# Routed experts of 16 slots: two experts per quadrant of 32 output rows, and a slot matrix from one comparison

### What is the reference?

```python
logits = x2d @ wg                              # x2d: layernorm of x, [128, 256]
gates = softmax(logits); idx = argmax(gates)   # top-1 expert of each token
mask = one_hot(idx, E)
loc = cumsum(mask, axis=0) - 1                 # place of the token in its expert's queue
mask = mask * (loc < C)
gate_s = sum(gates * mask, axis=-1)
loc_oh = one_hot(sum(loc * mask, axis=-1), C)
combine = (gate_s[:, None] * mask)[:, :, None] * loc_oh[:, None, :]
dispatched = einsum('sec,sm->ecm', combine > 0, x2d)
h = relu(einsum('ecm,emh->ech', dispatched, w1))   # w1: [8, 256, 1024]
eo = einsum('ech,ehm->ecm', h, w2)                 # w2: [8, 1024, 256]
x = x + einsum('sec,ecm->sm', combine, eo)
```

### What does the change do?

The slot matrix has 128 columns, 8 experts of 16. The counting matrix has 1024 subtracted on its diagonal, so that the count of a token in its own expert's column carries that bias, and one comparison with biased slot numbers yields the slot matrix; the mask is a comparison with the index, and four steps of VectorE between the count and the slot matrix go. The gathered tokens and the turned hidden rows are written into zero-padded tiles (`xd_z`, `hid_z`, cleared on GpSimd): for the even expert of a pair the 32 stationary columns hold its 16 slots and then zeros, for the odd one zeros and then its slots, and both accumulate into one quadrant. There is one group of 128 rows. The up projection runs in three column blocks (512, 256, 256); the 8 transposes go to four banks of two, each evicted by two instructions. The second expert weights are loaded as eight transfers of two experts by half of the hidden rows. Idle matmuls in the routing go from 3 and 4 to 2 and 1.

```diff
-CONST = {..., "causal": P, "slot": E * EW}
+CONST = {..., "causal": P, "slot": E * C, "experts": E, "count": P}
+        "slot": np.broadcast_to(np.arange(E * C) % C + 1 - BIG, (P, E * C)),
+        "experts": np.broadcast_to(np.arange(E), (P, E)),
+        "count": (r[:, None] <= r[None, :]) - BIG * np.eye(P),
...
+        UP = ((s_ps[1][:, 0:512], slice(0, 512)), (s_ps[1][:, 512:768], slice(512, 768)),
+              (s_ps[0][:, 0:256], slice(768, F)))
+        TURNED = (acc_ps, k_ps[:, 512:1024], v_ps, s_ps[0][:, 512:1024])
+        def padded(tile):
+            return tile.rearrange("p (n x) -> p n x", x=PAD)[:, :, 0:P]\
+                       .rearrange("p n (j c) -> p n j c", c=EW)[:, :, :, 0:C]
+        def hid_turned(i):
+            bank_ = TURNED[i][:, 0:2 * P].rearrange("p (f j h s) -> p f h j s", f=2, j=EG, h=2)
+            out_ = padded(hid_z[:, 2 * i:2 * i + 2, :].rearrange("p f x -> p (f x)"))
+            return [(out_[:, 2 * f:2 * f + 2, :, :], bank_[:, f, :, :, :]) for f in range(2)]
...
-            pe_idle(3)
+            pe_idle(2)
             pe.wait_ge(epi("mask"), 1)
-            nc.tensor.matmul(k_ps0[:, 0:E], causal, mask[:, :], ...)
-            pe_idle(4)
+            nc.tensor.matmul(k_ps0[:, 0:E], at["count"], mask[:, :], ...)
+            pe_idle(1)
...
-                nc.tensor.matmul(s_ps[0][:, e * 512:e * 512 + E * EW], xn[:, e * P:(e + 1) * P], disp[:, :], ...)
+                nc.tensor.matmul(s_ps[0][:, e * 512:e * 512 + E * C], xn[:, e * P:(e + 1) * P], disp[:, :], ...)
...
+            for bank_, cols in UP:
+                for h in range(2):
+                    for e in range(KT):
+                        for j in range(EG):
+                            mm = nc.tensor.matmul(bank_[EW * j:EW * j + EW, 0:cols.stop - cols.start],
+                                                  xd_z[:, e, h * P + EW * j:h * P + EW * j + EW],
+                                                  m1_sb[:, 2 * j + h, e, cols],
+                                                  start=(h == 0 and e == 0), stop=(h == 1 and e == KT - 1))
+                mm.then_inc(epi("up"), 1)
+            for i, bank_ in enumerate(TURNED):
+                pe.wait_ge(epi(("hid_a", "hid_a", "hid_a", "hid_b")[i]), (1, 1, 2, 1)[i])
+                for f in range(2):
+                    cols = slice((2 * i + f) * P, (2 * i + f + 1) * P)
+                    mm = nc.tensor.transpose(bank_[:, f * P:(f + 1) * P], hid[:, cols], ident)
+                mm.then_inc(epi("hid_t_ps"), 1)
+            for f in range(FT):
...
+                for h in range(2):
+                    for j in range(EG):
+                        mm = nc.tensor.matmul(k_ps0[EW * j:EW * j + EW, 0:D],
+                                              hid_z[:, f, h * P + EW * j:h * P + EW * j + EW],
+                                              m2_sb[:, 2 * j + h, f, :],
+                                              start=(f == 0 and h == 0), stop=(f == FT - 1 and h == 1))
+            mm.then_inc(epi("down"), 1)
...
+            nc.gpsimd.memset(xd_z[:, :, :], 0.0).then_inc(epi("padded"), 1)
+            nc.gpsimd.memset(hid_z[:, :, :], 0.0).then_inc(epi("padded"), 1)
...
-            nc.vector.tensor_copy(expert[:, :], top_at[:, 0:1]).then_inc(epi("expert"), 1)
-            nc.vector.tensor_scalar(mask[:, :], at["slot"][:, 0:E], expert[:, 0:1], None, ALU.is_equal)
+            nc.vector.tensor_tensor(mask[:, :], at["experts"], top_at[:, 0:1].to_broadcast([P, E]), ALU.is_equal)
...
-            (picked, place, beyond, slot_of)
-            nc.vector.tensor_scalar(disp[:, :], at["slot"], slot_of[:, 0:1], None, ALU.is_equal)
+            nc.vector.tensor_tensor(disp[:, :].rearrange("p (e s) -> p e s", e=E),
+                                    k_ps0[:, 0:E].unsqueeze(2).to_broadcast([P, E, C]),
+                                    at["slot"].rearrange("p (e s) -> p e s", e=E), ALU.is_equal)
```

More of the change, by code:

```diff
@@ L60 @@
 EG = P // EW
-NG = E // EG
+PAD = P + C
+BIG = 1024.0
 FIN = 1e20
 MAXK = 64
-CONST = {"ident": P, "pair": 2, "minus_eye": H, "causal": P, "slot": E * EW}
+CONST = {"ident": P, "pair": 2, "minus_eye": H, "causal": P, "slot": E * C, "experts": E, "count": P}
 EARLY = P + 2 + H
@@ L81, in constants @@
         "minus_eye": -1.0 * (r[:, None] - NSLOT * PR == np.arange(H)),
-        "slot": np.broadcast_to(np.arange(E * EW), (P, E * EW)),
+        "slot": np.broadcast_to(np.arange(E * C) % C + 1 - BIG, (P, E * C)),
+        "experts": np.broadcast_to(np.arange(E), (P, E)),
+        "count": (r[:, None] <= r[None, :]) - BIG * np.eye(P),
     }
@@ L182, in perceiver_kernel @@
         neg_top = sb("neg_top", [P, 1])
-        expert = sb("expert", [P, 1])
         exps = sb("exps", [P, E])
@@ L187, in perceiver_kernel @@
         mask = sb("mask", [P, E])
[L188 to L198, removed]
+        disp = sb("disp", [P, E * C])
+        disp_t = sb("disp_t", [P, T])
+        xd_z = sb("xd_z", [P, KT, 2 * PAD])
+        hid = sb("hid", [P, F])
+        hid_z = sb("hid_z", [P, FT, 2 * PAD])
+        eo = sb("eo", [P, D])
         res = sb("res", [P, D])
@@ L856, in pe_rest @@
             mm.then_inc(epi("logits_ps"), 1)
-            pe_idle(3)
+            pe_idle(2)
             pe.wait_ge(epi("mask"), 1)
-            nc.tensor.matmul(k_ps0[:, 0:E], causal, mask[:, :], start=True, stop=True).then_inc(epi("places_ps"), 1)
-            pe_idle(4)
+            nc.tensor.matmul(k_ps0[:, 0:E], at["count"], mask[:, :], start=True, stop=True).then_inc(epi("places_ps"), 1)
+            pe_idle(1)
             pe.wait_ge(epi("disp"), 1)
             for e in range(KT):
-                nc.tensor.matmul(s_ps[0][:, e * 512:e * 512 + E * EW], xn[:, e * P:(e + 1) * P], disp[:, :],
+                nc.tensor.matmul(s_ps[0][:, e * 512:e * 512 + E * C], xn[:, e * P:(e + 1) * P], disp[:, :],
@@ L865, in pe_rest @@
                                  start=True, stop=True).then_inc(epi("xd_ps"), 1)
-            for g in range(NG):
-                mm = nc.tensor.transpose(o_ps[0][:, g * T:(g + 1) * T], disp[:, g * P:(g + 1) * P], ident)
-            mm.then_inc(epi("disp_t_ps"), 1)
+            nc.tensor.transpose(k_ps0[:, 0:T], disp[:, :], ident).then_inc(epi("disp_t_ps"), 1)
             pe.wait_ge(pro("m1"), 16 * KT * E)
[L871 to L882, removed]
-                mm.then_inc(epi("up"), 1)
@@ L885, in pe_turn_hidden @@
[L885 to L891, removed]
-                mm.then_inc(epi("hid_t_ps"), 1)
[L894 to L902, removed]
@@ L904, in pe_rest @@
-            pe_up(0, 0)
-            pe_up(0, 1)
-            pe_up(1, 0)
-            pe.wait_ge(epi("disp_t"), 1)
[L908 to L924, removed]
+            pe.wait_ge(epi("xd_a"), 1)
+            pe.wait_ge(epi("xd_b"), 1)
+            for bank_, cols in UP:
[6 more added lines that the diff above has]
+                                                  start=(h == 0 and e == 0), stop=(h == 1 and e == KT - 1))
+                mm.then_inc(epi("up"), 1)
@@ new lines, in pe_rest @@
+            for i, bank_ in enumerate(TURNED):
[3 more added lines that the diff above has]
+                    mm = nc.tensor.transpose(bank_[:, f * P:(f + 1) * P], hid[:, cols], ident)
+                mm.then_inc(epi("hid_t_ps"), 1)
+            pe.wait_ge(epi("disp_t"), 1)
+            for f in range(FT):
+                if f % 2 == 0:
+                    pe.wait_ge(epi(("hid_t_a", "hid_t_b")[f // 2 % 2]), f // 4 + 1)
+                if f % 4 == 0:
+                    pe.wait_ge(epi(f"m2_{f // 4}"), 16 * EG)
+                for h in range(2):
[4 more added lines that the diff above has]
+                                              start=(f == 0 and h == 0), stop=(f == FT - 1 and h == 1))
@@ L926, in perceiver_kernel @@
+            mm.then_inc(epi("down"), 1)
+            pe.wait_ge(epi("eo"), 1)
+            nc.tensor.matmul(s_ps[1][:, 0:D], disp_t[:, :], eo[:, :], start=True, stop=True).then_inc(epi("combined"), 1)
         block = ctx.enter_context(nc.Block())
@@ L938, in _ @@
             if_overflowed(sp, general)
-            for e in range(E):
-                sp.dma_start(m2_sb[:, e, :, :], m2[e]).then_inc(epi(f"m2_{e // EG}"), 16)
+            for half in range(2):
+                fs = slice(half * FT // 2, (half + 1) * FT // 2)
+                for i in range(EG):
+                    sp.dma_start(m2_sb[:, 2 * i:2 * i + 2, fs, :],
+                                 m2[2 * i:2 * i + 2, :, fs, :].rearrange("e p f d -> p e f d"))\
+                      .then_inc(epi(f"m2_{half}"), 16)
             sp.wait_ge(epi("res"), 1)
@@ L990, in _ @@
             act.wait_ge(epi("neg_top"), 1)
-            act.wait_ge(epi("top_at"), 1)
             nc.scalar.activation(exps[:, :], v_ps[:, 0:E], ACT.Exp, bias=neg_top[:, 0:1],
                                  accum_out=exp_sum[:, 0:1]).then_inc(epi("exp_sum"), 1)
+            act.wait_ge(epi("padded"), 2)
             act.wait_ge(epi("xd_ps"), 1)
```

(50 more changed lines are left out.)

### What did one profiled run look like?

How to read it: one execution, slowest core, us unless ns; L and a number is a source line. 1 busy time by engine, 2 the same in 40 slices (tenths; PEclk the granted TensorE clock), 3 DMA queues, 4 the chain that set the end, 5 groups by cost and what they waited for, 6 DMA issues and landing times.

```text
span 398.2 us, 11956 instructions
## 1 busy us (share of the span) xinstructions
PE 377.8 (95%) x5263; PEld 333.2 (84%) x5265; DVE 136.9 (34%) x210; ACT 231.3 (58%) x266; POOL 7.7 (2%) x23
## 2 busy tenths in 40 slices
PE   7969999999999999999999999999999998877797
PEld 4858989999999999999999999999999997755343
DVE  3744332343234323432343233323332321025422
ACT  2526676587568765776577657765776576700010
POOL 4200000000000000000000000000000000000000
PEclk9989999999999999999999999999999999989999
DMA  7697787786878768888777878867676467029800
GB/s 255 139 251 177 196 198 173 193 222 162 227 198 210 192 174 217 209 188 208 214 200 178 216 199 214 214 147 175 156 182 152 90 160 191 23 63 426 357 2 16
DMA packets 34597, 73.31 MB, mean 184 GB/s; under 512 B 6512, under 2 KB 21488, under 8 KB 33520
## 3 DMA queue, kind: packets, MB, share of 16 engines
q1 hardware_dynamic: 33376, 71.01, 67.3%
q10 hardware_dynamic: 1168, 1.52, 1.6%
HBM read 33.05 MB, written 0.13 MB: 83 GB/s over the span
## 4 chain that ended last, share of the span: by engine, by line
PE 86%; SPq 4%; DMA 3%; DVE 2%; issue 2%; ACT 1%; POOL 0%; POOLq 0%; DVEq 0%; ACTq 0%
PE s_ps L368 23%; PE acc_ps L376 22%; PE v_ps L359 17%; PE k_ps L350 16%; SPq L271 4%; DMA kst<-k_lo 2%; PE s_ps L879 2%; DMA ctx_f<-in_ctx_t 1%; PE k_ps L898 1%; PE v_ps L898 1%; ACT weights L532 1%; PE k_ps L388 1%; PE acc_ps L842 1%; PE k_ps L717 0%; PE s_ps L829 0%
## 5 line engine op out<-in xcount | busy, mean ns | idle before, releaser
L532 ACT ACTIVATE weights<-s_ps 128x1024 f32<-128x1024 f32 x196 | 198.6, 1026 | 107.7 <-PE s_ps L368 78.2
L368 PE MATMUL s_ps<-q_st,kst 128*128 128x256 f32 x784 | 128.4, 286 | 5.9 <-DMA kst<-k_lo 4.0
L368 PEld LDWEIGHTS s_ps<-q_st,kst 128*128 128x128 f32 x784 | 112.6, 190 | 21.0 <-issue 5.1
L376 PE MATMUL acc_ps<-weights,v_st 128*17 128x128 f32 x3136 | 91.0, 273 | 1.1 <-issue 1.1
L376 PEld LDWEIGHTS acc_ps<-weights,v_st 128*17 128x17 f32 x3136 | 83.6, 98 | 4.8 <-issue 1.4
L611 DVE COPY v_st<-v_ps 128x512 f32<-128x512 f32 x48 | 33.2, 692 | 131.1 <-PE v_ps L359 131.1
L604 DVE TENSOR_TENSOR k_lo<-k_ps,k_hi 128x512 fp32r<-128x512 f32 (+1 forms) x50 | 33.9, 681 | 75.3 <-ACT k_hi L525 75.3
L359 PE MATMUL v_ps<-wv_hi,ctx_hi 128*128 128x256 f32 x196 | 39.9, 286 | 0.3 <-DVE v_st L611 0.3
L359 PE MATMUL v_ps<-wv_lo,ctx_hi 128*128 128x256 f32 x196 | 39.8, 285 | 0.0
L359 PE MATMUL v_ps<-wv_hi,ctx_lo 128*128 128x256 f32 x196 | 39.4, 283 | 0.0
L350 PE MATMUL k_ps<-ctx_lo,wk_hi 128*128 128x512 f32 x96 | 37.3, 395 | 0.0
(11 more groups left out here) (137 smaller groups left out, 128.8 us busy)
## 6 DMA issues: line engine op xcount, KB each, us to landing
kst<-k_hi SPq DMA_DIRECT2D x188, 128.0 KB, 2.6
ctx_f<-in_ctx_t SPq DMA_DIRECT2D x49, 256.0 KB, 4.5
kst<-k_lo SPq DMA_DIRECT2D x96, 128.0 KB, 2.4
m_sb<-in_m SPq DMA_DIRECT2D x16, 512.0 KB, 4.2
m_sb<-in_m SPq DMA_DIRECT2D x8, 1024.0 KB, 12.6
wq_sb<-in_wq SPq DMA_DIRECT2D x1, 768.0 KB, 6.3
w_sb<-in_w SPq DMA_DIRECT2D x1, 768.0 KB, 5.8
kst<-k_hi SPq DMA_DIRECT2D x8, 64.0 KB, 2.3
```

What stands on the lines that cost most here:

```text
L368: mm = nc.tensor.matmul(dst[:, j * 2 * T:(j + 1) * 2 * T], kst[b][:, p, key0:key0 + P], q_st[:, p, :, :].rearrange("p a q -> p (a q)"), st ...
L376: mm = nc.tensor.matmul(acc_ps[PR * quad:PR * quad + VC, place * T:(place + 1) * T], v_st[b][:, t, half * HH + h, :], w[:, h * T:(h + 1) * T],
L532: nc.scalar.activation(weights[g % WRING][:, :], s_ps[g % 2][:, :], ACT.Exp).then_inc(fast("weights"), 1)
```

### What were the times without the change?

| | before |
|---|---|
| time, median of 3 (lowest to highest) | 400.9 us (399.14 to 401.0) |
| the profiled execution: its time, its span | 400.12 us, 398.2 us |
| mean granted TensorE clock | 0.991 |
| PE busy over the span | 377.8 us (95%) |
| logits ready to slot matrix done, by the chain | 373.23 to 375.90 us |
| gather, up, turns, down, combine, by the chain | 375.95 to 395.25 us |

### What did the forecast say?

The last 23 us were taken as an unoverlapped chain: small VectorE steps in the routing, then dense TensorE work from the up projection on. 1.8 + 1.0 - 0.15, about 2.65 us, gave 398.2 us, between 396.9 and 399.6.

### Did it help?

The edit cost 0.71% of the run time.

Over 15 runs of each kernel the change takes 402.45 us (401.26 to 405.45) where the kernel before takes 400.0 us (397.38 to 402.87): a ratio of 1.0071, 95% interval 1.0047 to 1.0096. It is slower, by about 2.5 us in the medians. The profiled execution took 404.71 us, with a span of 402.8 us.

The account below looks back on a forecast made before the run.

Parts of the forecast that it names:

- The routing gets 1.8 us shorter: Routing: fewer VectorE steps, a narrower slot matrix, and a shorter gather and eviction together save 1.8 us.
- The estimate of 0.7 us for the gather of 128 columns: Routing: the gather, 1.15 us for 256 moving columns, was estimated at 0.7 us with 128.
- Eight of sixteen transposes go, 1.0 us: Experts: one batch of eight transposes goes, 1.02 us, entered in the sum as 1.0.
- The down projection waits 0.15 us for the first turned rows: Experts: without two groups hiding each other's evictions, down waits for the first turned pair; 0.15 us given back.
- The clearing of the padded tiles on GpSimd falls in an idle stretch: GpSimd: the clearing was said to fall in an idle stretch; the sum has no term for it.
- The up projection keeps its time: Experts: all weights still stream through with the same columns, so up (48 records in 5.36 us, 64 in all) is unchanged.
- the strongest way to slower is the clock: Up projection: with four idle matmuls gone, half could run at 1.2 GHz, 3.6 us more; slower overall had chance 0.06.
- the 401.9 us named for this way: Whole kernel: time if half of the up projection ran at 1.2 GHz, 3.6 us above the predicted 398.2 us.
- the gain that had been forecast: Whole kernel: about 2.65 us less, to 398.2 us; faster by over 0.5% was given 0.68.

### Why was the prediction wrong?

The prediction named 398.2 us and a kernel faster by 2.65 us; measured were 402.45 us, slower than 400.0.

- *The routing gets 1.8 us shorter.* It did: from the top of the logits to the first up matmul 2.73 us instead of 4.44, so 1.71 less. The estimate of 0.7 us for the gather of 128 columns came out at 0.73.
- *Eight of sixteen transposes go, 1.0 us.* They did: 1.03 us for the eight that stay, 2.05 before.
- *The down projection waits 0.15 us for the first turned rows.* It did not: in the chain the down matmuls follow the last transpose without a gap. The down projection takes 7.09 us where it took 7.04.
- *The clearing of the padded tiles on GpSimd falls in an idle stretch, and so costs nothing.* This is the step that failed, and it is the main cause of the slower kernel. GpSimd was idle for 12 us there, but the start of its clearing falls together with the one VectorE instruction that waits for GpSimd's result, `xn`, the output of the layer norm before the self-attention: `xn` became ready when GpSimd finished its scale factor `rstd`, and GpSimd went on to the clearing at the same moment. `xn` took 2.59 us instead of 0.41, until the clearing was over, and its turned copy came 2.43 us later. Meanwhile TensorE stood idle for 3.4 us, its clock fell to 1.2 GHz, and the projection behind took 5.00 us instead of 2.92, another 2.08 us. The projection ran at 1.2 GHz for all or most of its length in the three profiled kernels with the early clearing, and at 2.4 GHz in the three without it. With the clearing moved behind `xn`, and nothing else touched, the changed kernel took 398.94 us, a ratio of 0.9983 to the kernel before; with the clearing alone put into the kernel before, that one took 404.09 us, a ratio of 1.0126. Moving it gave back 3.5 us; putting it in cost 3.8 us by the medians and 5.0 us by the ratio.
- *The up projection keeps its time; the strongest way to slower is the clock, since four idle matmuls go: half of the up projection at 1.2 GHz, 3.6 us.* The sum had nothing for this, and here too it missed: the clock stood at 1.2 GHz at the start of the up projection and cost 1.37 us (8.58 against 7.21). This alone does not make the kernel slower than before: with only the clearing moved, the up projection took 8.66 us and the kernel 398.94 us. That the 401.9 us named for this way lies near the measured 402.45 is chance. With the idle matmuls put back and the early clearing left, the up projection took 7.09 us and the kernel still 402.5 us. With the late clearing and the idle matmuls back, it took 397.76 us, a ratio of 0.9942: about the gain that had been forecast. Over all runs the mean granted clock points the same way: a median of 0.991 in the kernel before, 0.982 after the change, 0.987 with the clearing moved or with the idle matmuls back, 0.991 with both.

The Trainium skill describes such a hold in "SBUF — State Buffer", section "Who interferes with whom": VectorE and GpSimd share one pair of ports to SBUF, and where a VectorE instruction needs the pair, as a `tensor_scalar` in a two-port mode does, the one that issues second is blocked for the whole of the first. The traces agree on the order and on the full block: the clearing began at 359.06, `xn` at 359.14, and `xn` ended 0.14 us after the clearing. The runs show the hold itself; that the ports are its reason is not shown by any of them.

What stays open is what makes TensorE's clock fall in the routing. The single profiles show a fall there at 381 us after the change, at 372 us with the late clearing, at 372 us with the late clearing and the idle matmuls back, and at 375 us in the kernel before with the clearing added; they show none with only the idle matmuls back and none in the kernel before. So three and four idle matmuls did not keep the clock up in two of the four kernels that have them. But in all four it was back at 1.00 when the up projection began, which then took 7.09 to 7.21 us; with two and one it took 8.58 and 8.66 us. No run here isolates one cause.

### What carries over to other kernels?

Before work is put on an engine that stands idle, look at who starts at the same moment: here GpSimd's idle stretch began exactly when VectorE's critical instruction was released, and a wait for that instruction, one line, gave back 3.5 us. An instruction that is held shows as a longer busy time of the same shape, not as idle time, so compare durations line by line and not only the waits. And a hold on the chain is paid twice where TensorE's clock falls behind it: 2.4 us of waiting cost another 2.1 us in matmuls that had not changed.

### What did the hardware show that was not expected?

A `tensor_scalar` of 256 columns from SBUF to SBUF waited 2.2 us for a clearing on GpSimd that only writes, while a copy of the same size out of PSUM, begun during the clearing in the kernel with the added wait, took its usual 0.42 us. That the held instruction undisturbed takes 0.41 us, as long as that copy, does not tell its cost per column: in the kernel before, a `tensor_scalar` from SBUF to SBUF with one scalar per partition took 0.35 us for 256 columns and 0.48 us for 512, so about 0.5 ns a column, and a copy out of PSUM 0.42 and 0.69 us, so about 1.0 ns. Two clearings in a row held it as one; it did not get in between them, although the second was a separate instruction. By the two clearings (0.58 us for 576 columns, 2.02 us for 2304) a column costs about 0.83 ns, and a clearing some 0.1 us besides.

The clock also fell where TensorE was at work, with short matmuls: in the changed kernel it went to 0.50 at 381 us, after two microseconds in which TensorE was busy for 0.67 and 0.82 of the time. In the kernel before it stayed at 1.00 through the same stage, with 0.72 and 0.59 busy from 374 to 376 us, and with the clearing added to that kernel it fell there too. So a granted clock of 1.00 in one trace is no margin that one can spend.
